# A transformer block on eight cores: reordering the work of an attention head, moving its combination to VectorE, and moving three loads

**Profile.** One profiled execution on the slowest core, in us unless ns is written; L12 is line 12 of the kernel. 1 busy time (PEld: TensorE's weight loads), 2 busy tenths in 40 slices (PEclk: granted clock), 3 DMA queues, 4 the chain that ended last, 5 costly groups with the idle time before them and its releaser, 6 DMA issues.

```text
span 3127.0 us, 35712 instructions; the slowest of 8 cores (3119.1 to 3127.0 us)
## 1 busy us (share of the span) xinstructions
PE 2446.3 (78%) x12688; PEld 1123.3 (36%) x12688; DVE 832.2 (27%) x2563; ACT 785.3 (25%) x1674; POOL 20.3 (1%) x27
## 2 busy tenths in 40 slices
PE   1635483475447344999999999999999999999995
PEld 0212232232223221443444444444444444444443
DVE  4202314433441441221221221221221222222223
ACT  3313433333333331220221221221221211212210
POOL 0000000000000000000000000000000000000000
PEclk9766585576558556999999999999999999999996
DMA  3060000000003003003205105106006015024014
GB/s 116 4 118 1 1 14 1 1 14 1 1 1 68 1 1 55 1 1 63 45 1 77 31 1 89 20 1 101 7 13 95 1 24 84 1 36 73 1 54 161
DMA packets 33517, 107.90 MB, mean 35 GB/s; under 512 B 1200, under 2 KB 1456, under 8 KB 32320
## 3 DMA queue, kind: packets, MB, share of 16 engines
q0 software_dynamic: 25616, 75.56, 15.3%
q1 hardware_dynamic: 7728, 30.05, 3.0%
HBM read 168.59 MB, written 8.39 MB: 57 GB/s over the span
## 4 chain that ended last, share of the span: by engine, by line
PE 75%; DVE 10%; issue 5%; ACT 4%; DMA 3%; another core or an unknown queue 2%; DVEq 0%; ACTq 0%; SPq 0%; POOL 0%; POOLq 0%
PE ps_y L791 28%; PE ps_m1a L760 15%; PE ps_m1b L760 14%; PE ps_s L389 5%; PE ps_a L575 2%; PE ps_s L681 2%; DVE tmpsb L617 1%; PE ps_s L491 1%; ACT ethead L499 1%; DMA y<-ybuf 1%; PE ps_lg L231 1%; DMA ohbf<-oh 1%; PE ps_t L640 1%; DMA x_tm<-x 1%
## 5 line engine op out<-in xcount | busy, mean ns | idle before, releaser
L791 PE MATMUL ps_y<-h1g,w2sb 128*128 128x512 bf16 x4096 | 893.0, 379 | 0.0
L791 PEld LDWEIGHTS ps_y<-h1g,w2sb 128*128 128x128 bf16 x4096 | 398.1, 98 | 483.0 <-issue 7.2
L760 PE MATMUL ps_m1a<-xn_bf,w1sb 128*128 128x512 bf16 x2048 | 495.9, 386 | 2.4
L760 PE MATMUL ps_m1b<-xn_bf,w1sb 128*128 128x512 bf16 x2048 | 492.2, 384 | 0.0
L770 DVE TENSOR_TENSOR h1g<-h1t,gbc 128x512 bf16<-128x512 bf16 x512 | 217.7, 425 | 787.4 <-ACT h1t L767 787.4
L797 DVE TENSOR_TENSOR out_acc<-out_acc,ps_y 128x512 bf16<-128x512 bf16 x256 | 176.0, 687 | 709.3 <-PE ps_y L791 709.3
L767 ACT ACTIVATE h1t<-ps_m1a,b1sb 128x512 bf16<-128x512 f32 x256 | 175.9, 687 | 732.3 <-PE ps_m1a L760 732.3
L760 PEld LDWEIGHTS ps_m1a<-xn_bf,w1sb 128*128 128x128 bf16 x2048 | 200.9, 99 | 255.9 <-issue 25.0
L760 PEld LDWEIGHTS ps_m1b<-xn_bf,w1sb 128*128 128x128 bf16 x2048 | 202.8, 99 | 250.3 <-issue 15.4
L767 ACT ACTIVATE h1t<-ps_m1b,b1sb 128x512 bf16<-128x512 f32 x256 | 176.0, 687 | 275.9 <-PE ps_m1b L760 275.9
L491 PE MATMUL ps_s<-qfm,kfm 64*128 64x256 bf16 x128 | 48.2, 377 | 191.4 <-ACT ethead L499 191.4
(11 more groups left out here) (116 smaller groups left out, 1571.2 us busy)
## 6 DMA issues: line engine op xcount, KB each, us to landing
w1sb<-w POOLq DMA_DIRECT2D x8, 4096.0 KB, 29.6
w2sb<-w POOLq DMA_DIRECT2D x8, 4096.0 KB, 30.3
x_tm<-x SPq DMA_DIRECT2D x4, 2048.0 KB, 20.5
y<-ybuf SPq DMA_DIRECT2D x16, 512.0 KB, 2.7
qsw<-qfm SPq DMA_DIRECT2D x8, 512.0 KB, 5.4
x2a<-x SPq DMA_DIRECT2D x1, 4096.0 KB, 16.5
x2b<-x SPq DMA_DIRECT2D x1, 4096.0 KB, 16.6
wqsb<-wqt POOLq DMA_DIRECT2D x1, 2048.0 KB, 16.8
```

The costliest lines, as they stand in the source:

```text
L760: t_mm = em.op("tensor", lambda t, hh=hh, kk=kk, tt=tt, bk=bk: t.matmul(bk[:, :], w1sb[:, kk, 128 * hh:128 * hh + 128], xn_bf[:, kk, SEG * ...
L791: t_mm = em.op("tensor", lambda t, dd=dd, hh=hh, slot=slot, e=e, bk=bk: t.matmul(bk[:, :], w2sb[:, hh, 128 * dd:128 * dd + 128], h1g[:, sl ...
```

**Old kernel.**

| | us |
|---|---|
| median of 3 executions | 3130.48 (3127.99 to 3134.72) |
| the profiled execution, its own time | 3128.3 |
| its span, slowest core (all cores) | 3127.0 (3119.1 to 3127.0) |
| TensorE matmul busy | 2446.3 (78%) |
| VectorE busy | 832.2 (27%) |
| ScalarE busy | 785.3 (25%) |

**Reference program.**

```python
xn = _layernorm(x)                       # x: (8, 2048, 1024)
x = x + attn(xn) + ffn(xn)

def attn(x):                             # H=16 heads of 64, SEG=512, 4 segments
    # per segment and head: q, k, v (512 x 64)
    sq, sk = elu(q) + 1.0, elu(k) + 1.0
    z = z + sk.sum(axis=-2, keepdims=True)
    att_dot = softmax(q @ k.T * scale) @ v
    att_mem = (sq @ mem) / (sq @ z)      # as the einsum has it: sq's row sum, times z
    mem = mem + sk.T @ v
    att = sigmoid(betas) * att_mem + (1.0 - sigmoid(betas)) * att_dot
    # y = att.reshape(SEG, H * 64) @ Wout.T, segment after segment

def ffn(x):                              # 8 experts of 1024 -> 2048 -> 1024
    probs = softmax(x @ Wr + br); expert = argmax(probs)
    # out = max_prob * (relu(x @ W1[e] + b1[e]) @ W2[e] + b2[e]), e = expert of the token
```

**Change tried.**

- Head: TensorE's score products come in pairs of instructions, one pair for each of four key chunks. All four pairs stood ahead of the products for z, for the memory's numerator and for the memory update. Now two pairs stand ahead of them and two behind.
- Head: the combination of the two attention terms took ScalarE copies with a scale (PSUM to SBUF) and then VectorE products. Now VectorE reads PSUM with a fused operation of two multiplications, and ScalarE has no part in it.
- Head: four transposes of 64 columns become two of 128, and the two copies behind them read 128 partitions by 128 elements in place of 64 by 256.
- Loads: wq and wk are no longer held back until the first stage has ended (wv and wo are, as before). To make room the scratch of the squares has one buffer in place of two. The products still wait for all four weights.
- Loads: b2 and the one-hot table are issued on GpSimd's queue ahead of the first w2 (4 MB as stored), not behind it.

```diff
--- before.py
+++ after.py
@@ -150,7 +150,7 @@
     st2 = sb(p1, "st2", [128, 4, TC], F32)
     colbuf = sb(p1, "colbuf", [128, CH, 512], F32)
     logits_sb = sb(p1, "logits_sb", [E, T], F32)
-    sqscr = sb(p1, "sqscr", [128, 2, D], F32)
+    sqscr = sb(p1, "sqscr", [128, 1, D], F32)
     msk = sb(p1, "msk", [128, TC, E], F32)
     exps = sb(p1, "exps", [128, TC, E], F32)
     gtm = sb(p1, "gtm", [128, TC, E], F32)
@@ -181,10 +181,10 @@
     for tc in range(TC):
         t_s1 = em.op("vector", lambda v, tc=tc: v.reduce_sum(stats[:, 0, tc:tc + 1], x_tm[:, tc, :], axis=AX.X),
                      waits=[t_x[tc // 4]], inc="sv")
-        t_sqa = em.op("scalar", lambda a, tc=tc: a.activation(sqscr[:, tc % 2, :], x_tm[:, tc, :], AF.Square,
+        t_sqa = em.op("scalar", lambda a, tc=tc: a.activation(sqscr[:, 0, :], x_tm[:, tc, :], AF.Square,
                                                               accum_out=stats[:, 1, tc:tc + 1]),
-                      waits=tmax(t_x[tc // 4], sq_tok[tc % 2]), inc="sa")
-        sq_tok[tc % 2] = t_sqa
+                      waits=tmax(t_x[tc // 4], sq_tok[0]), inc="sa")
+        sq_tok[0] = t_sqa
     nmean, gm2, vpe, rstd, nmr, sd = (stats[:, i, :] for i in range(2, 8))
     t_a = em.op("vector", lambda v: v.tensor_scalar_mul(nmean, stats[:, 0, :], -1.0 / D), waits=[t_s1], inc="sv")
     t_b = em.op("vector", lambda v: v.tensor_mul(gm2, nmean, nmean), waits=[t_a], inc="sv")
@@ -349,9 +349,9 @@
     ps_zat = pt(p2p, "ps_zat", [128, 512])
 
     em.op("gpsimd", lambda g: g.dma_start(wqsb[:, :, :], wqt_h.rearrange("p (c d) -> p c d", c=CH)),
-          waits=[t_p1_free], inc="sgc", amt=16)
+          inc="sgc", amt=16)
     em.op("gpsimd", lambda g: g.dma_start(wksb[:, :, :], wkt_h.rearrange("p (c d) -> p c d", c=CH)),
-          waits=[t_p1_free], inc="sgc", amt=16)
+          inc="sgc", amt=16)
     em.op("gpsimd", lambda g: g.dma_start(wvsb[:, :, :], wvt_h.rearrange("p (c d) -> p c d", c=CH)),
           waits=[t_p1_free], inc="sgc", amt=16)
     em.op("gpsimd", lambda g: g.dma_start(wosb[:, :, :], wot_h.rearrange("p (c d) -> p c d", c=CH)),
@@ -481,7 +481,8 @@
                 t_att_ev_last = t_sqh
                 continue
             t_S = {}
-            for tc_ in (0, 2, 1, 3):
+
+            def s_pair(tc_, h=h, par=par):
                 b = 0 if tc_ < 2 else 64
                 cc4 = (tc_ % 2) * 4
                 bname = "s0" if b == 0 else "s64"
@@ -495,15 +496,18 @@
                 t_Smm = em.op("tensor", lambda t, b=b, cc4=cc4, h=h, bk=bk, ro=rhs_odd: t.matmul(
                     bk[:, 256:512], kfm[b:b + 64, h, cc4:cc4 + 4, 0:32], ro[b:b + 64, h, 0:CH, 0:32],
                     start=False, stop=True, skip_group_check=True), inc="sp")
-                t_qsw_free = t_Smm
                 tE = em.op("scalar", lambda a, tc_=tc_, par=par, bk=bk: a.activation(
                     ethead[:, par, tc_, :], bk[:, :], AF.Exp, scale=0.125),
                     waits=tmax(t_Smm, slot_cons.get(("ethead", par))), inc="sa")
                 t_S[tc_] = tE
                 cons[bname] = tE
+                return t_Smm
+
+            s_pair(0)
+            t_qsw_free = s_pair(2)
 
...
             t_NU0 = t_NU = t_memmm = None
             if s > 0:
@@ -544,6 +549,9 @@
             slot_cons[("vperm", par)] = t_memmm
             slot_cons[("sqh", par)] = t_NU if s > 0 else t_sqh
 
+            s_pair(1)
+            s_pair(3)
+
             if _alvl < 6:
                 t_att_ev_last = [("sp", em.cnt["sp"])]
                 continue
@@ -583,6 +591,7 @@
             if _alvl < 7:
                 t_att_ev_last = t_AD
                 continue
+            slotmap = {0: 0, 2: 1, 1: 2, 3: 3}
             t_rd = em.op("vector", lambda v, par=par: v.reciprocal(
                 rdc[:, par, :], ps_a0[:, 0:4, 64:65]),
                 waits=tmax(t_AD, slot_cons.get(("rd", par))), inc="sv")
@@ -590,72 +599,55 @@
             if s > 0:
                 t_rm1 = em.op("vector", lambda v, par=par: v.reciprocal(
                     rmc[:, par, 0:2], ps_a0[:, 4:6, 64:65]),
-                    waits=tmax(t_AD, slot_cons.get(("rm", par))), inc="sv")
+                    waits=tmax(slot_cons.get(("rm", par))), inc="sv")
                 t_rm = em.op("vector", lambda v, par=par: v.reciprocal(
-                    rmc[:, par, 2:4], ps_a64[:, 0:2, 64:65]), waits=[t_AD], inc="sv")
-                pass
-            if s > 0:
-                t_zbg = em.op("scalar", lambda a, par=par: a.copy(zbg[:, par, :], ps_a0[:, 6, 0:64]),
-                              waits=tmax(t_AD, t_rd, t_rm1, slot_cons.get(("zbg", par))), inc="sa")
-            t_c1 = [None] * 4
-            t_c2 = [None] * 4
+                    rmc[:, par, 2:4], ps_a64[:, 0:2, 64:65]), inc="sv")
+                t_zbg = em.op("vector", lambda v, par=par: v.tensor_copy(
+                    zbg[:, par, :], ps_a0[:, 6, 0:64]),
+                    waits=tmax(slot_cons.get(("zbg", par))), inc="sv")
+            t_attp = [None] * 4
+            t_st2l = None
             for uc in range(4):
-                t_c1[uc] = em.op("scalar", lambda a, uc=uc, par=par: a.activation(
-                    c1sb[:, par, uc, :], ps_a0[:, uc, 0:64], AF.Copy, scale=rdc[:, par, uc:uc + 1]),
-                    waits=tmax(t_rd, t_rm1, slot_cons.get(("c1", par))), inc="sa")
+                sl = slotmap[uc]
+                t_st1 = em.op("vector", lambda v, uc=uc, sl=sl, par=par, h=h: v.scalar_tensor_tensor(
+                    attpre[:, par, sl, :], ps_a0[:, uc, 0:64], rdc[:, par, uc:uc + 1],
+                    omgf[:, 64 * h:64 * h + 64], ALU.mult, ALU.mult),
+                    waits=tmax(t_rd, t_omg, slot_cons.get(("attpre", par))), inc="sv")
                 if s > 0:
                     nsrc = (ps_a0[:, 4 + uc, 0:64] if uc < 2 else ps_a64[:, uc - 2, 0:64])
-                    t_c2[uc] = em.op("scalar", lambda a, uc=uc, par=par, nsrc=nsrc: a.activation(
-                        c2sb[:, par, uc, :], nsrc, AF.Copy, scale=rmc[:, par, uc:uc + 1]),
-                        waits=tmax(t_rm1, t_rm, slot_cons.get(("c2", par))), inc="sa")
-            t_attp = [None] * 4
-            for uc in range(4):
-                t_m1c = em.op("vector", lambda v, uc=uc, par=par, h=h: v.tensor_mul(
-                    attpre[:, par, uc, :], c1sb[:, par, uc, :], omgf[:, 64 * h:64 * h + 64]),
-                    waits=tmax(t_c1[uc], t_omg, slot_cons.get(("attpre", par))), inc="sv")
-                if s > 0:
-                    t_t2 = em.op("vector", lambda v, uc=uc, par=par: v.tensor_mul(
-                        tmpsb[:, par, uc, :], c2sb[:, par, uc, :], zbg[:, par, :]),
-                        waits=tmax(t_c2[uc], t_zbg), inc="sv")
-                    t_attp[uc] = em.op("vector", lambda v, uc=uc, par=par: v.tensor_add(
-                        attpre[:, par, uc, :], attpre[:, par, uc, :], tmpsb[:, par, uc, :]),
-                        waits=[t_t2], inc="sv")
+                    t_st2l = em.op("vector", lambda v, uc=uc, par=par, nsrc=nsrc: v.scalar_tensor_tensor(
+                        tmpsb[:, par, uc, :], nsrc, rmc[:, par, uc:uc + 1],
+                        zbg[:, par, :], ALU.mult, ALU.mult),
+                        waits=tmax(t_rm1, t_rm, t_zbg), inc="sv")
+                    t_attp[uc] = em.op("vector", lambda v, uc=uc, sl=sl, par=par: v.tensor_add(
+                        attpre[:, par, sl, :], attpre[:, par, sl, :], tmpsb[:, par, uc, :]),
+                        waits=[t_st2l], inc="sv")
                 else:
-                    t_attp[uc] = t_m1c
...
+                    t_attp[uc] = t_st1
+            t_comb = tmax(*t_attp)
+            slot_cons[("rd", par)] = t_comb
             if s > 0:
-                slot_cons[("rm", par)] = t_c2[3]
-                slot_cons[("zbg", par)] = t_attp[3]
-            slot_cons[("c1", par)] = t_attp[3]
-            slot_cons[("c2", par)] = t_attp[3]
-            cons["a0"] = tmax(t_c1[3], (t_c2[1] if s > 0 else None), t_rd, t_rm1,
-                              (t_zbg if s > 0 else None))
-            cons["a64"] = tmax((t_c2[3] if s > 0 else None), t_rm, cons["a64"])
+                slot_cons[("rm", par)] = t_comb
+                slot_cons[("zbg", par)] = t_comb
+            cons["a0"] = tmax(t_comb, t_rd, t_rm1, t_zbg)
+            cons["a64"] = tmax(t_comb, t_rm, cons["a64"])
...
-            t_aT = [None] * 4
-            for uc in range(4):
-                t_aT[uc] = em.op("tensor", lambda t, uc=uc, par=par: t.transpose(
-                    ps_t0[0:64, 256 + 128 * uc:384 + 128 * uc], attpre[:, par, uc, :], idb[:, :]),
-                    waits=tmax(t_attp[uc], cons["t0"]), inc="sp")
...
+            t_aT = [None] * 2
+            for pi in range(2):
+                t_aT[pi] = em.op("tensor", lambda t, pi=pi, par=par: t.transpose(
+                    ps_t0[:, 256 + 128 * pi:384 + 128 * pi], attpre[:, par, 2 * pi:2 * pi + 2, :], idb[:, :]),
```

(62 more changed lines are left out.)

**After the run.** Run time went down by 3.2%.

The changed kernel takes 3028.65 us (median) against 3128.35 us of the kernel before in the same comparison: a ratio of 0.9677 (0.9666 to 0.9687), 99.7 us less. The prediction had been 3009 us, 2982 to 3045. The profiled execution took 3027.16 us, with spans of 3015.1 to 3025.9 us.

What follows compares the result with a forecast made beforehand. The engine-to-engine chain, once per head, was taken to bound the first 1,235 us, with the experts' TensorE work behind it unchanged. Savings of 74 + 16 + 25 + 7 = 122 us gave 3009 us, range 2982 to 3045.

Steps and rivals of the forecast that it cites:

- early weight loads: Start: two of four loads leave the 55.17 us wait, 27 us; input delayed 18, square buffer about 2; 7 us net.
- The order of the scores: Later-segment heads: reciprocal chain moved ahead of the second score pair hides behind exponentials, about 1.15 us gone per head.
- The stretch behind the products: Later-segment heads: no 0.55 us VectorE wait for ScalarE, two transposes, full-width copies; together 0.4 us per head.
- a bit dearer: Combination: VectorE keeps its three-step sequence per block, with PSUM operands slightly costlier; no separate size given.
- First-segment heads: 16 heads: memory products and sums go behind the exponential, two transposes fewer, no ScalarE hop; about 1.0 us each, 16 us.
- The one-hot table: Expert start: the 28.92 us wait ends after some 4 us with the table ahead of the large load; 25 us.

**Why the prediction was right, and where its terms were off.**

The kernel went from 3128.35 to 3028.65 us; the forecast was 3009 us with 2982 to 3045. A gain of 122 us had been added up and 99.7 were measured; what is missing lies mostly in the heads of the later segments (13 us) and in the early weight loads (7 us). "Later heads" are the 48 of the three later segments, and a head's two stretches are from its first transposes to the end of its attention products, and from there to the next head. The main cause is the shorter chain inside the attention heads, 76 of the 101 us by which the profiled span fell, and within it the order of the score products: with that order alone taken back the kernel took 3085.47 us, 56.8 us more.

1. *The order of the scores, forecast at 1.15 us per later-segment head and part of 1.0 in the first.* Right in mechanism and nearly in size. VectorE's reciprocal chain (0.56, 0.22 and 0.22 us; in the first segment the memory products, 0.35 us) stood between the last scores and the attention products; now it runs ahead of the second pair's exponentials. The products end 1.04 us earlier in later heads (7.81 to 6.77 us from the head's start) and 0.42 us in first-segment heads. That the size came so near is in part luck, because two effects that the forecast did not have nearly cancel: the attention products now run beside the second pair of exponentials and end 0.52 us behind the last, where it was 2.25 us, but that last exponential ends about 0.66 us later in the head, since its scores now stand behind the memory's products and ScalarE idles for them (0.99 us, 0.33 before).

2. *The stretch behind the products, forecast at 0.4 us per later-segment head.* This is a term that was mis-sized: it is some 0.25 us (4.86 to 4.60). The forecast removed the wait of 0.55 us for ScalarE but put the fused operations down as only "a bit dearer": they take 0.28 us in place of 0.22, and the four blocks of the combination 2.97 in place of 2.56 us, which gives back 0.4 us. The wider transposes and copies are worth 0.16 us per head (taken back alone: 3038.8 us, 10 us more). Together with point 1 the later segments gained 61 us, where 74 were forecast.

3. *The combination's move to VectorE has an effect that the forecast did not have.* The combination starts 0.51 us sooner behind the products and takes 0.41 us longer, so I called the move nearly a wash before I tried it; but with it alone taken back the kernel took some 3048 us, 20 us more. Per later head 0.31 us came back: 0.12 behind the products, as those two numbers say, and 0.19 ahead of their end. The 0.19 us are seen on TensorE at the memory numerator: 0.11 us more of issue time before its products and some 0.1 us more in them. It fits with a second semaphore to wait for there, which was not isolated.

4. *First-segment heads, forecast at 16 us.* Right: 14.8 us, per head 0.42 us ahead of the products' end and 0.53 behind it. Four fused operations run back to back there in 0.87 us, since no addition stands between them.

5. *The one-hot table, forecast at 25 us.* Right: the wait fell from 28.92 to 3.30 us, the stretch by 27, and with the table behind w2 again the kernel took 3055.0 us, 26.4 us more.

6. *The early weight loads, forecast at 7 us net.* The mechanism was right, the size of the delay was not: I put it at 18 us, and it was 25 (x landed at 57.8 in place of 32.9 us). The wait for weights fell by 27 us and the single square buffer took some 2, so nothing was left. With both loads held back as before the kernel took 3027.58 us, 1 us from the changed one; with both issued when x had landed it took 3003.42 us, 25 us faster, with the same short wait for the weights. So the gain was there and was spent on sharing the DMA engines with the one load that everything waited for. The Trainium skill, "DMA: Bandwidth & Descriptors", section "Issuing engines are not separate DMA queues", says that transfers started from different engines run on the same 16 DMA engines and interleave; these runs agree, by the 25 us.

The parts taken back one at a time come to 57 + 20 + 10 + 26 = 113 us, 13 more than the whole change gave. They are not independent. Some 9 of the 13 us are one pair, the order of the scores and the combination: the 0.19 us ahead of the products' end (48 heads, 9 us) are lost by ScalarE's copies only with the new order. With the old order the products end at 7.81 us with the copies (the kernel before) and at 7.83 without them (the order alone taken back). The remaining 4 us are too small to tell from the 2 to 3 us by which the kernel before itself differed between comparisons.

**What to carry to other kernels.**

In a chain of small operations over several engines, look first at what stands between two dependent steps only because of the order of emission: moving it behind a step that waits for another engine anyway gave over half of this gain, with no work removed. A prefetch should start when the transfer that everything waits for has landed, not with it, where the DMA engines are idle behind that transfer: here that was worth 25 us, and the prefetch beside it nothing. Put a small load that is needed now ahead of a large one that is needed later on the same queue.

**What the runs showed of the hardware that was not expected.**

Sharing cost the input 25 us, nearly the whole time of the two weight loads (28.8 us from issue to landing where they ran behind x), and the DMA engines stayed busy all through. Stretches of the kernel before (us, the engines' busy time with counts, then granted TensorE clock, DMA share, GB/s):

```profile
5.00:15.00 10.00, 0.00 (x0) 0.00 (x0) 0.69 (x1) 2.34 (x2) 0.00 (x0) 1.00 0.99 291
```

and of the changed kernel:

```profile
5.00:15.00 10.00, 0.00 (x0) 0.00 (x0) 0.00 (x0) 0.00 (x0) 0.00 (x0) 1.00 0.95 168
...
35.00:45.00 10.00, 0.00 (x0) 0.00 (x0) 0.00 (x0) 0.00 (x0) 0.00 (x0) 1.00 1.02 345
```

and of the changed kernel with the two loads issued behind x, so that they run alone here:

```profile
35.00:45.00 10.00, 0.00 (x0) 0.00 (x0) 10.00 (x10) 9.27 (x17) 0.00 (x0) 1.00 0.98 156
```

While the weight loads, which turn f32 into bf16, run beside x, the engines are as busy as before but move 168 GB/s by this count (291 before), and 345 once the weights have landed (at about 35 us). Part of that is the count: it lists a weight of 4 MB in f32 as 2048 KB, its size in bf16, and the two loads without x show 156 GB/s, too, with the engines as busy. So busy engines in the slices of a page do not say how fast the awaited load advances.

The scratch of the squares with one buffer makes each of ScalarE's 16 squares wait for the one before: starts 1.24 us apart (57.87 to 59.11) in place of 1.04, so that ScalarE ends behind VectorE's sums, and VectorE then waits 1.2 us for it.
